# Layer-norm scalars, normalized y and the order of POOL's work in a fused three-layer graph network

## The chip, the cores and the metric

One core of one Trainium2 chip runs the whole program. The time is that of the device, in microseconds (us), of one execution. The engines are TensorE (PE in the rows), VectorE (DVE), ScalarE (ACT), GpSimd (POOL) and SyncE (SP, which issues the transfers).

## The reference

128 inputs of 64 nodes with 256 features, and an adjacency matrix for each:

```
h = relu(layernorm(x))                       # no gain, no offset
for l in 0, 1, 2:
    scores = leaky(h @ a_i + (h @ a_j).T + attn_b, 0.2), -inf where adj + eye == 0
    u  = h + softmax(scores) @ h
    hn = layernorm(u) * g1 + beta1
    y  = hn + gelu(hn @ W1 + b1) @ W2 + b2   # 256 -> 1024 -> 256
    h  = layernorm(y) * g2 + beta2
x = x + h
r = relu(layernorm(x))
out = x + r + r @ (wl_0 + wl_1) + sum over neighbours of bias[adj]
```

## The kernel before, in words

The rows of x (8192 of them) are cut into 16 groups of 512 rows, held as four tiles of 128 rows x 256 (R = 4). A unit is one group in one layer, 48 in all. `ORDER` gives the layer of each unit; it starts with 0000111021202, goes through 012 in the middle (units 15 to 35 are seven such triples) and ends with 002011112222. Every engine runs `body(j)` for j from -3 to 50, with a chunk loop c = 0 to 7 in it. In `body(j)` the names are `now` = unit j, `w` = unit j+1, `s` = j+2, `e` = j+3, `v` = j-1, `a2` = j-2, `a3` = j-3. We call `body(j)` with its eight chunks a slot.

In a slot TensorE does, for chunk c, the first product of `now` (L1035, six matmuls into one of HELD = 3 buffers ps_h), then small work, then the second product three chunks back (L1048). The small work is the transposes of the attention weights of `w` at c == 0, the mix of `w` at c == 1 (L1090, into ps_a), the spread of `s` at c == 2 (L1118), and for the last map L1103 and L1135. First product c may not overwrite its buffer before VectorE has made act_lo of chunk c - 3.

ScalarE does, per chunk, Gelu in place (L681) and act_hi (L685). In between, at c == 3, it writes h of `w` from ps_a (L673 for two tiles, L708 for the other two, L714 for h_hi), at c == 4 the exponentials of `s` (L725, with two table loads), and at c == 5 the normalized y of `v`, called xn (L730; xn is the tile y itself). Entry of a new group (L661) is at c == 1 and 2, the last norm (L744, L748) at c == 2.

VectorE does act_lo (L977), the attention sums of `s` (L852), the statistics (bn_stats, bn_aggr into mv), var and neg_mean from mv (L834, L835), y of `v` at c == 3 from ps_f and hb (L878), h_lo at c == 5 (L904), the masks of a new group there too when `e` is a layer-0 unit (L933, L936), and softmax's sums at c == 6.

POOL does rstd = var ** -0.5 and shift = -mean * rstd (L538, L540) for each of the layer norms (U for u, Y for y, IN for the entry, LAST), hb = h * g1 (L588) and hb + c1 (L604, c1 = beta1 + b2), x = xn * g2 + beta2 (L622, L626), x_again = x + beta2 of the last layer (L571), and diag for the spread (L555).

All engines work through their own queue in order and wait on semaphores. The single tile h is guarded on ScalarE's side by

```
act.wait_ge(u_rstd, w.done(2, 2))
wait(act, hg_ready, w.done(R))        # products h*g1 of all units up to now
wait(act, h_lo_ready, w.done(1))
```

and a Gelu that is queued behind h waits with it.

Of the kernel before, what the change touches and what calls it, by code (L numbers as in the profile page):

```python
# [120 lines left out]
def gnn_block(nc, x, adj, adjt_g, attn_w, attn_b, w1, b1, w2, b2, g1, g1_row, beta1, beta1_row, g2, beta2, wl, lab, out):  # L121
# [7 lines left out]
    with ctx:  # L129
# [380 lines left out]
        def _(pool):  # L510
# [25 lines left out]
            def scale_and_shift(ln, done, value):  # L536

                nc.gpsimd.tensor_tensor(rstd[:, ln, :], var[:, ln, :], half[:, :], ALU.pow).then_inc(done, 1)  # L538
                pool.wait_ge(done, value)
                nc.gpsimd.tensor_tensor(shift[:, ln, :], neg_mean[:, ln, :], rstd[:, ln, :], ALU.mult).then_inc(done, 1)  # L540

            def enter(e):
                if e.starts():
                    n = e.group()
                    pool.wait_ge(in_var, n * 2 + 2)

                    wait(pool, in_ready, (n - 1) * R)
                    scale_and_shift(LN_IN[e.group() % 2], in_rstd, n * 2 + 1)
# [9 lines left out]
            def body(j):  # L558
# [5 lines left out]
                if j == -2:  # L564
                    enter(e)
                if v.ends():
# [5 lines left out]
                if a2.ends() and now.there():  # L572
                    g = a2.group()
                    pool.wait_ge(last_var, g * 2 + 2)
                    scale_and_shift(LN_LAST, last_rstd, g * 2 + 1)
                if w.there():

                    pool.wait_ge(u_var, w.done(2, 2))
                    scale_and_shift(LN_U, u_rstd, w.done(2, 1))
                if j == -1:  # L580
                    spread_sums(s)
                    enter(e)
                    pool.wait_ge(rows_in, 16 * 5)
                if w.there():
                    pool.wait_ge(h_ready, w.done(R, R))
                    wait(pool, y_ready, upto(v, 2))
                    for r in range(R):
                        nc.gpsimd.tensor_tensor(hb[w.j % 2][:, r, :], h[:, r, :], g1_r[:, w.p, :], ALU.mult).then_inc(hg_ready, 1)  # L588
                if v.there():
                    pool.wait_ge(y_var, v.done(2, 2))  # L590
                    scale_and_shift(LN_Y, y_rstd, v.done(2, 1))
                if a2.ends() and not now.there():
                    g = a2.group()
                    pool.wait_ge(last_var, g * 2 + 2)
                    scale_and_shift(LN_LAST, last_rstd, g * 2 + 1)
# [5 lines left out]
                if w.there():  # L601
# [6 lines left out]
                if v.there():  # L608
# [9 lines left out]
                    for r in range(R):  # L618
# [7 lines left out]
                        nc.gpsimd.tensor_tensor(to[:, r, :], to[:, r, :], rest(r), ALU.add).then_inc(x_ready, 1)  # L626

# [3 lines left out]
        def _(act):  # L631
# [32 lines left out]
            def body(j):  # L664
                a3, a2, v, now, w, s, e = (Unit(j + i) for i in (-3, -2, -1, 0, 1, 2, 3))
                for c in range(C):
# [59 lines left out]
                    if c == 5 and v.there():  # L726

                        act.wait_ge(y_rstd, v.done(2, 2))
                        for r in range(R):
                            nc.scalar.activation(xn[:, r, :], y[:, r, :], ACT.Identity, bias=shift[:, LN_Y, r:r + 1],  # L730
                                                 scale=rstd[:, LN_Y, r:r + 1]).then_inc(xn_ready, 1)
# [34 lines left out]
        def _(dve):  # L766
# [60 lines left out]
            def aggregate(ln, mv_done, mv_value, var_done, eps=EPS, scale=1.0):  # L827

                for r in range(R):
                    nc.vector.bn_aggr(mv[:, ln, r, :], stats[:, ln, r, :]).then_inc(mv_done, 1)
                dve.wait_ge(mv_done, mv_value)
                nc.vector.tensor_scalar(var[:, ln, :], mv[:, ln, :, 1], eps, scale, ALU.add, ALU.mult).then_inc(var_done, 1)  # L834
                nc.vector.tensor_scalar(neg_mean[:, ln, :], mv[:, ln, :, 0], -1.0, None, ALU.mult).then_inc(var_done, 1)  # L835

            def body(j):
                a3, a2, v, now, w, s, e = (Unit(j + i) for i in (-3, -2, -1, 0, 1, 2, 3))
                for c in range(C):
# [60 lines left out]
                    if c == 5 and w.there():  # L900
# [4 lines left out]
                                                       op0=ALU.mult, op1=ALU.subtract).then_inc(h_lo_ready, 1)  # L905
                    if c == 5 and a2.ends() and a2.group() == G - 1:
# [280 lines left out]
```

## Time and profile before

| | before |
|---|---|
| median of 3 runs | 1348.7 us (1348.41 to 1348.93) |
| profiled execution | 1348.55 us |
| its span | 1346.4 us |
| TensorE busy | 1271.3 us, 94% |
| VectorE busy | 1109.9 us, 82% |
| ScalarE busy | 1061.1 us, 79% |
| POOL busy | 880.3 us, 65% |

The span is from the first to the last instruction of the profiled execution; what lies outside it, 2.15 us, is launch and end. Busy shares are averages over the whole span. A row of a timeline gives the start, how long it took, engine, line, operation, what it writes and reads, the count of merged instructions, and in brackets the idle time of the engine just before it with what ended that.

### The profile page before, as it was taken

What the parts mean: (1) busy time and instruction counts of PE and PEld (TensorE: products, weight loads), DVE (VectorE), ACT (ScalarE), POOL (GpSimd) and SP (SyncE); (2) the same over time, 40 slices, a digit from 0 to 9 for tenths busy, and PEclk for the clock granted to TensorE, in tenths of its full rate; (3) what the DMA queues carried; (4) which work ended last, traced back from release to release, by engine and by line L of the source; (5) the groups of instructions that cost most, each with busy time, mean ns of one, the idle gap of its engine ahead of it and who ended that gap; (6) DMA issues with size and microseconds to landing.
All of it is one profiled execution on the core that took longest, in us unless ns stands there. A gap on an engine that the chain in (4) does not pass through costs nothing.

```text
span 1346.4 us, 25112 instructions
## 1 busy us (share of the span) xinstructions
PE 1271.3 (94%) x8496; PEld 884.4 (66%) x8496; DVE 1109.9 (82%) x3242; ACT 1061.1 (79%) x1735; POOL 880.3 (65%) x1153
## 2 busy tenths in 40 slices
PE   5799999989999999999999999999999999999995
PEld 4576666666666667676676767767676776776663
DVE  6888888888888889888888988888988778878655
ACT  3777877878788878878887888788978877777883
POOL 2655765775666856776676667658775775676662
PEclk9899999999999999999999999999999999999997
DMA  8211211213223222231322213123220311211133
GB/s 278 40 48 32 37 48 32 62 33 56 60 48 80 59 56 52 36 75 28 64 59 55 52 27 82 32 55 87 56 52 17 70 34 32 46 26 32 40 86 102
DMA packets 177679, 76.28 MB, mean 57 GB/s; under 512 B 146128, under 2 KB 173840, under 8 KB 177552
## 3 DMA queue, kind: packets, MB, share of 16 engines
q1 hardware_dynamic: 177552, 74.69, 24.3%
q8 instruction: 67, 1.10, 0.3%
q14 instruction: 60, 0.49, 0.1%
HBM read 32.72 MB, written 8.39 MB: 31 GB/s over the span
## 4 chain that ended last, share of the span: by engine, by line
PE 40%; ACT 21%; DVE 16%; POOL 9%; issue 9%; DMA 3%; SPq 0%; ACTq 0%; POOLq 0%; DVEq 0%
PE ps_h L1035 15%; PE ps_f L1048 15%; ACT ps_h L681 5%; DVE dots_junk L852 5%; PE ps_a L1090 4%; DVE act_lo L977 4%; ACT y L730 3%; ACT L681 2%; ACT L725 2%; DMA stage<-in_x 2%; ACT act_hi L685 2%; DVE stats L870 2%; PE ps_a L1135 2%; POOL rstd L538 2%; PE ps_t L1073 1%
## 5 line engine op out<-in xcount | busy, mean ns | idle before, releaser
L1035 PE MATMUL ps_h<-ht,w_hi 128*128 128x512 f16 x1536 | 458.1, 380 | 21.3 <-DVE act_lo L977 15.2
L1048 PE MATMUL ps_f<-w_hi,act_hi 128*128 128x256 f16 x1536 | 419.2, 273 | 14.7 <-DVE y L878 14.0
L1048 PE MATMUL ps_f<-w_hi,act_lo 128*128 128x256 f16 x1536 | 419.2, 273 | 0.0
L1048 PE MATMUL ps_f<-w_lo,act_hi 128*128 128x256 f16 x1536 | 419.2, 273 | 0.0
L681 ACT ACTIVATE ps_h<-ps_h,b_f 128x512 f32<-128x512 f32 x384 | 251.2, 654 | 168.1 <-PE ps_h L1035 166.6
L977 DVE SCALAR_TENSOR_TENSOR act_lo<-ps_h,act_hi 128x512 f16<-128x512 f32 x384 | 263.5, 686 | 131.6 <-ACT act_hi L685 127.8
L588 POOL TENSOR_TENSOR hb<-h,g_r 128x256 f32<-128x256 f32 x192 | 192.2, 1031 | 180.2 <-ACT h L708 180.2
L1035 PE MATMUL ps_h<-ht,w_lo 128*128 128x512 f16 x768 | 291.6, 380 | 0.0
L685 ACT ACTIVATE act_hi<-ps_h 128x512 f16<-128x512 f32 x384 | 229.3, 597 | 12.2
L1035 PEld LDWEIGHTS ps_h<-ht,w_hi 128*128 128x128 f16 x1536 | 147.3, 98 | 136.2 <-DVE act_lo L977 24.0
L538 POOL TENSOR_TENSOR rstd<-var,half 128x4 f32<-128x4 f32 x128 | 134.2, 1048 | 118.2 <-DVE neg_mean L835 118.2
L1048 PEld LDWEIGHTS ps_f<-w_hi,act_hi 128*128 128x128 f16 x1536 | 150.6, 98 | 70.0 <-issue 23.7
L1048 PEld LDWEIGHTS ps_f<-w_lo,act_hi 128*128 128x128 f16 x1536 | 150.5, 98 | 51.1 <-issue 0.3
L1048 PEld LDWEIGHTS ps_f<-w_hi,act_lo 128*128 128x128 f16 x1536 | 150.5, 98 | 17.6
L604 POOL TENSOR_TENSOR hb<-hb,c_r 128x256 f32<-128x256 f32 x192 | 151.6, 819 | 0.2
L1035 PEld LDWEIGHTS ps_h<-ht,w_lo 128*128 128x128 f16 x768 | 75.2, 98 | 90.9 <-issue 0.6
L852 DVE CUSTOM_DVE_ANT_0 dots_junk<-xs,attn_r,attn_b_r 128x256 f32<-128x256 f32 x192 | 123.0, 641 | 10.0 <-POOL xs L626 7.8
L852 DVE CUSTOM_DVE_ANT_0 dots_junk<-xs,attn_r 128x256 f32<-128x256 f32 x192 | 124.6, 649 | 0.0
L626 POOL TENSOR_TENSOR xs<-xs,beta_r 128x256 f32<-128x256 f32 x128 | 101.0, 789 | 10.0
L730 ACT ACTIVATE y<-y,shift,rstd 128x256 f32<-128x256 f32 x192 | 99.1, 589 | 9.0 <-POOL shift L540 9.0
L622 POOL TENSOR_TENSOR xs<-y,g_r 128x256 f32<-128x256 f32 x128 | 104.9, 819 | 0.0
L1090 PE MATMUL ps_a<-xs,pt 128*128 128x256 f32 x384 | 94.4, 389 | 6.6 <-ACT pt L704 6.3
(105 smaller groups left out, 1917.5 us busy)
## 6 DMA issues: line engine op xcount, KB each, us to landing
x_in<-in_x SPq DMA_DIRECT2D x16, 512.0 KB, 4.6
stage<-in_x SPq DMA_DIRECT2D x16, 512.0 KB, 3.9
out<-stage SPq DMA_DIRECT2D x32, 256.0 KB, 2.2
stage<-in_w SPq DMA_DIRECT2D x6, 1024.0 KB, 7.9
adjt_in<-in_adj_t SPq DMA_DIRECT2D x32, 128.0 KB, 3.3
adj_in<-in_adj SPq DMA_DIRECT2D x16, 128.0 KB, 2.6
attn_r<-in_attn_w SPq DMA_DIRECT2D x1, 768.0 KB, 5.2
ht<-h_hi SPq DMA_TRANSPOSE x48, 3.1
```

Source lines behind the costliest of these rows:

```text
L538: nc.gpsimd.tensor_tensor(rstd[:, ln, :], var[:, ln, :], half[:, :], ALU.pow).then_inc(done, 1)
L588: nc.gpsimd.tensor_tensor(hb[w.j % 2][:, r, :], h[:, r, :], g1_r[:, w.p, :], ALU.mult).then_inc(hg_ready, 1)
L604: nc.gpsimd.tensor_tensor(hb[w.j % 2][:, r, :], hb[w.j % 2][:, r, :], c1_r[:, w.p, :], ALU.add).then_inc(hb_ready, 1)
L622: nc.gpsimd.tensor_tensor(to[:, r, :], xn[:, r, :], g2_r[:, v.p, :], ALU.mult).then_inc(xg_ready, 1)
L681: nc.scalar.activation(held[:, :], held[:, :], ACT.Gelu, bias=b1_f[:, now.p, c:c + 1], scale=1.0 / (SA * SW)).then_inc(act_ready, 1)
L685: nc.scalar.activation(act_hi[:, c % RING, :], held[:, :], ACT.Copy, scale=SA).then_inc(act_hi_ready, 1)
L730: nc.scalar.activation(xn[:, r, :], y[:, r, :], ACT.Identity, bias=shift[:, LN_Y, r:r + 1], scale=rstd[:, LN_Y, r:r + 1]).then_inc(xn_read ...
L852: nc.vector.tensor_tensor_reduce(dots_junk[:, i, :], xs[X_OF[s.j]][:, r, :], attn_r[:, s.p, i, :], 1.0 / SA, attn_b_r[:, s.p:s.p + 1] if i ...
L977: nc.vector.scalar_tensor_tensor(out=act_lo[:, chunk % RING, :], in0=ps_h[(of.j * C + chunk) % HELD][:, :], scalar=SA, in1=act_hi[:, chunk ...
L1035: mm = nc.tensor.matmul(ps_h[(v.j * C + c) % HELD][:, :], a[:, v.p, k, c * P:(c + 1) * P], ht[v.j % 2][:, b, :, k, :], start=(k == 0 and n ...
L1048: mm = nc.tensor.matmul(ps_f[r // 2][:, r % 2, :], a[:, c % RING, r * P:(r + 1) * P], b[:, v.p, c, :], start=(c == 0 and r % 2 == 0 and n ...
L1090: mm = nc.tensor.matmul(ps_a[r // 2][:, r % 2, :], pt[:, r, :], xs[X_OF[w.j]][:, r, :], start=True, stop=True)
```

## The change

It has four parts. On POOL, `h * g1` of a unit is done one slot later than before: in `body(j)` for `now`, behind the shift of U for `w`, where before it was for `w` itself, behind h of `w`. Also on POOL, hb's sum with c1 goes from ahead of x's products to behind them, and x_again goes behind `h * g1`. The normalized y (xn) moves from ScalarE to VectorE, at the same c == 5, behind h_lo, as (y - mean) * rstd, so Y needs no neg_mean and no shift. And var (plus epsilon, with its scale) and neg_mean are made by POOL from mv, where VectorE made them.

```diff
+            def variance(ln, done, eps=EPS, scale=1.0):
+                nc.gpsimd.tensor_scalar(var[:, ln, :], mv[:, ln, :, 1], eps, scale, ALU.add, ALU.mult).then_inc(done, 1)
+
+            def scale_and_shift(ln, var_done, var_value, done, value, eps=EPS, scale=1.0):
+
+                variance(ln, var_done, eps, scale)
+                nc.gpsimd.tensor_scalar(neg_mean[:, ln, :], mv[:, ln, :, 0], -1.0, None, ALU.mult).then_inc(var_done, 1)
+                pool.wait_ge(var_done, var_value)
...
                 if w.there():
-                    pool.wait_ge(u_var, w.done(2, 2))
-                    scale_and_shift(LN_U, u_rstd, w.done(2, 1))
+                    pool.wait_ge(u_mv, w.done(R, R))
+                    scale_and_shift(LN_U, u_var, w.done(2, 2), u_rstd, w.done(2, 1), eps=EPS * SA ** 2)
...
-                if w.there():
-                    pool.wait_ge(h_ready, w.done(R, R))
-                    wait(pool, y_ready, upto(v, 2))
+                if now.there():
+                    pool.wait_ge(h_ready, now.done(R, R))
+                    wait(pool, y_ready, a2.done(2, 2))
                     for r in range(R):
-                        nc.gpsimd.tensor_tensor(hb[w.j % 2][:, r, :], h[:, r, :], g1_r[:, w.p, :], ALU.mult).then_inc(hg_ready, 1)
+                        nc.gpsimd.tensor_tensor(hb[now.j % 2][:, r, :], h[:, r, :], g1_r[:, now.p, :], ALU.mult).then_inc(hg_ready, 1)
...
                 if v.there():
-                    pool.wait_ge(y_var, v.done(2, 2))
-                    scale_and_shift(LN_Y, y_rstd, v.done(2, 1))
+                    pool.wait_ge(y_mv, v.done(R, R))
+                    variance(LN_Y, y_var)
+                    pool.wait_ge(y_var, v.done(1, 1))
+                    nc.gpsimd.tensor_tensor(rstd[:, LN_Y, :], var[:, LN_Y, :], half[:, :], ALU.pow).then_inc(y_rstd, 1)
...
-                if w.there():
-                    pool.wait_ge(hg_ready, w.done(R, R))
-                    for r in range(R):
-                        nc.gpsimd.tensor_tensor(hb[w.j % 2][:, r, :], hb[w.j % 2][:, r, :], c1_r[:, w.p, :], ALU.add).then_inc(hb_ready, 1)
...
                         nc.gpsimd.tensor_tensor(to[:, r, :], to[:, r, :], rest(r), ALU.add).then_inc(x_ready, 1)
+
+                if now.there():
+                    pool.wait_ge(hg_ready, now.done(R, R))
+                    for r in range(R):
+                        nc.gpsimd.tensor_tensor(hb[now.j % 2][:, r, :], hb[now.j % 2][:, r, :], c1_r[:, now.p, :], ALU.add).then_inc(hb_ready, 1)
...
-                    if c == 5 and v.there():
-
-                        act.wait_ge(y_rstd, v.done(2, 2))
-                        for r in range(R):
-                            nc.scalar.activation(xn[:, r, :], y[:, r, :], ACT.Identity, bias=shift[:, LN_Y, r:r + 1],
-                                                 scale=rstd[:, LN_Y, r:r + 1]).then_inc(xn_ready, 1)
...
-                dve.wait_ge(mv_done, mv_value)
-                nc.vector.tensor_scalar(var[:, ln, :], mv[:, ln, :, 1], eps, scale, ALU.add, ALU.mult).then_inc(var_done, 1)
-                nc.vector.tensor_scalar(neg_mean[:, ln, :], mv[:, ln, :, 0], -1.0, None, ALU.mult).then_inc(var_done, 1)
...
+                    if c == 5 and v.there():
+
+                        dve.wait_ge(y_rstd, v.done(1, 1))
+                        for r in range(R):
+                            nc.vector.tensor_scalar(xn[:, r, :], y[:, r, :], mv[:, LN_Y, r, 0:1], rstd[:, LN_Y, r:r + 1],
+                                                    ALU.subtract, ALU.mult).then_inc(xn_ready, 1)
```

The first place is POOL's queue in slot 21, a layer-0 slot in the middle. Before, from x_again on (stage_1 is x_again's buffer; the first rstd and shift are those of U, the second those of Y; x_1 is x of the last layer):

```order
L571 TENSOR_TENSOR stage_1<-stage_1,beta_r 128x256 x4
L538 TENSOR_TENSOR rstd<-var,half 128x4
L540 TENSOR_TENSOR shift<-neg_mean,rstd 128x4
L588 TENSOR_TENSOR hb<-h,g_r 128x256 x4
L538 TENSOR_TENSOR rstd<-var,half 128x4
L540 TENSOR_TENSOR shift<-neg_mean,rstd 128x4
L604 TENSOR_TENSOR hb<-hb,c_r 128x256 x4
L622 TENSOR_TENSOR x_1<-y,g_r 128x256
L626 TENSOR_TENSOR x_1<-x_1,stage_1 128x256
```

POOL's queue of the changed kernel in the same slot, from U's var to the first of x (three more pairs of x and then L635, hb's sum, follow):

```order
L537 TENSOR_SCALAR var<-mv 128x4
L542 TENSOR_SCALAR neg_mean<-mv 128x4
L544 TENSOR_TENSOR rstd<-var,half 128x4
L546 TENSOR_TENSOR shift<-neg_mean,rstd 128x4
L588 TENSOR_TENSOR hb<-h,g_r 128x256 x4
L594 TENSOR_TENSOR stage_1<-stage_1,beta_r 128x256 x4
L537 TENSOR_SCALAR var<-mv 128x4
L599 TENSOR_TENSOR rstd<-var,half 128x4
L626 TENSOR_TENSOR x_1<-y,g_r 128x256
L630 TENSOR_TENSOR x_1<-x_1,stage_1 128x256
```

The product hb<-h,g_r stands in the same place of the list, but it reads the h of the slot before, so that ScalarE's next h now comes after it and not before it; x_again is behind it, and hb's sum has left the stretch.

VectorE's queue in the same slot before, from the act_lo of chunk 2 (act_lo is written once per chunk; L832 and the two rows behind it are Y's):

```order
L977 SCALAR_TENSOR_TENSOR act_lo<-ps_h2,act_hi 128x512
L832 BN_AGGR mv<-stats 128x2 x4
L834 TENSOR_SCALAR var<-mv 128x4
L835 TENSOR_SCALAR neg_mean<-mv 128x4
L977 SCALAR_TENSOR_TENSOR act_lo<-ps_h0,act_hi 128x512
L904 SCALAR_TENSOR_TENSOR h_lo<-h,h_hi 128x1024
L933 TENSOR_TENSOR adj_f<-adj_in,delta 128x256
L936 TENSOR_SCALAR off4<-adj_f 128x256
L977 SCALAR_TENSOR_TENSOR act_lo<-ps_h1,act_hi 128x512
```

and VectorE's queue of the changed kernel there:

```order
L982 SCALAR_TENSOR_TENSOR act_lo<-ps_h2,act_hi 128x512
L835 BN_AGGR mv<-stats 128x2 x4
L982 SCALAR_TENSOR_TENSOR act_lo<-ps_h0,act_hi 128x512
L903 SCALAR_TENSOR_TENSOR h_lo<-h,h_hi 128x1024
L909 TENSOR_SCALAR y<-y,mv,rstd 128x256 x4
L938 TENSOR_TENSOR adj_f<-adj_in,delta 128x256
L941 TENSOR_SCALAR off4<-adj_f 128x256
L982 SCALAR_TENSOR_TENSOR act_lo<-ps_h1,act_hi 128x512
```

Here var and neg_mean are gone, and the four tiles of xn (y<-y,mv,rstd) have come between h_lo and the act_lo of chunk 4.

## Rows read from the trace of the kernel before

**Rows 1.** The page: its head, and busy time by engine.

```profile
span 1346.4 us, 25112 instructions
PE 1271.3 (94%) x8496; PEld 884.4 (66%) x8496; DVE 1109.9 (82%) x3242; ACT 1061.1 (79%) x1735; POOL 880.3 (65%) x1153
```

**Rows 2.** Waits: engine, line, releaser, total us, times, longest.

```profile
POOL hb L588 <- ACT h L708: 180.2, 47, 6.8
...
ACT h L673 <- POOL shift L540: 37.1, 23, 6.8
...
PE ps_h L1035 <- DVE act_lo L977: 15.2, 24, 1.6
...
PE ps_f L1048 <- DVE y L878: 14.0, 16, 1.8
```

**Rows 3.** Busy time in four slots: stretch, us, busy (count) by engine.

```profile
core 0: us, PE busy (x) PEld busy (x) DVE busy (x) ACT busy (x) POOL busy (x), PEclk, DMA share, GB/s
167.91:193.84 25.93, 24.43 (x165) 16.77 (x163) 21.45 (x58) 19.54 (x32) 17.16 (x22) 1.00 0.21 50
573.59:600.75 27.16, 27.16 (x193) 19.72 (x191) 23.72 (x69) 21.87 (x37) 18.31 (x25) 1.00 0.30 76
600.75:624.86 24.11, 24.11 (x166) 16.98 (x164) 21.29 (x60) 19.80 (x34) 17.64 (x24) 1.00 0.20 45
624.86:653.12 28.26, 26.61 (x174) 17.46 (x172) 23.09 (x68) 24.21 (x41) 18.98 (x25) 1.00 0.25 36
```

**Rows 4.** Groups by line and form on POOL: busy us, mean ns.

```profile
L588 POOL TENSOR_TENSOR hb<-h,g_r 128x256 f32<-128x256 f32 x192 | 192.2, 1031 | 180.2 <-ACT h L708 180.2
...
L604 POOL TENSOR_TENSOR hb<-hb,c_r 128x256 f32<-128x256 f32 x192 | 151.6, 819 | 0.2
L538 POOL TENSOR_TENSOR rstd<-var,half 128x4 f32<-128x4 f32 x128 | 134.2, 1048 | 118.2 <-DVE neg_mean L835 118.2
...
L571 POOL TENSOR_TENSOR stage<-stage,beta_r 128x256 f32<-128x256 f32 x64 | 44.4, 725 | 27.3 <-DMA stage<-in_x 27.3
...
L540 POOL TENSOR_TENSOR shift<-neg_mean,rstd 128x4 f32<-128x4 f32 x128 | 33.1, 259 | 10.0
```

**Rows 5.** Timeline of TensorE: two stalls, and two first products of the layer-0 slot's end.

```profile
559.12 0.27 PE L1048 MATMUL ps_f<-w_hi,act_hi 128*128 128x256 f16 x1 [0.92 <-DVE y L878]
...
622.25 0.59 PE L1035 MATMUL ps_h<-ht,w_hi 128*128 128x512 f16 x2
...
624.86 0.59 PE L1035 MATMUL ps_h<-ht,w_hi 128*128 128x512 f16 x2
...
638.65 0.27 PE L1048 MATMUL ps_f<-w_hi,act_hi 128*128 128x256 f16 x1 [0.93 <-DVE y L878]
```

**Rows 6.** Timeline of ScalarE in the layer-0 slot: h, and xn.

```profile
613.07 1.00 ACT L673 ACTIVATE h<-ps_a,shift,rstd 128x256 f32<-128x256 f32 x2
...
623.34 2.06 ACT L730 ACTIVATE y<-y,shift,rstd 128x256 f32<-128x256 f32 x4
```

**Rows 7.** Timeline of VectorE: off in an early slot, then the layer-0 slot.

```profile
266.68 0.29 DVE L936 TENSOR_SCALAR off<-adj_f 128x256 f32<-128x256 f32 x1
...
609.09 0.37 DVE L832 BATCH_NORM_AGGREGATE mv<-stats 128x2 f32<-128x6 f32 x4
...
617.58 1.22 DVE L904 SCALAR_TENSOR_TENSOR h_lo<-h,h_hi 128x1024 f16<-128x1024 f32 x1
618.71 0.95 DVE L933 TENSOR_TENSOR adj_f<-adj_in,delta 128x256 f32<-128x256 int32 x1
619.70 0.70 DVE L936 TENSOR_SCALAR off<-adj_f 128x256 f32<-128x256 f32 x1
620.32 0.68 DVE L977 SCALAR_TENSOR_TENSOR act_lo<-ps_h,act_hi 128x512 f16<-128x512 f32 x1
...
623.47 0.69 DVE L977 SCALAR_TENSOR_TENSOR act_lo<-ps_h,act_hi 128x512 f16<-128x512 f32 x1 [0.71 <-ACT act_hi L685]
```

**Rows 8.** Timeline of POOL in the layer-0 slot: x_again, U's rstd and shift.

```profile
607.88 2.77 POOL L571 TENSOR_TENSOR stage<-stage,beta_r 128x256 f32<-128x256 f32 x4 [0.96 <-DMA stage<-in_x]
610.62 1.01 POOL L538 TENSOR_TENSOR rstd<-var,half 128x4 f32<-128x4 f32 x1
611.71 0.20 POOL L540 TENSOR_TENSOR shift<-neg_mean,rstd 128x4 f32<-128x4 f32 x1
```

More of the change, by code:

```diff
@@ L565, in body @@
                     enter(e)
+                if a2.ends() and now.there():
+                    g = a2.group()
+                    pool.wait_ge(last_mv, g * R + R)
+                    scale_and_shift(LN_LAST, last_var, g * 2 + 2, last_rstd, g * 2 + 1, scale=SL ** -2)
+                if w.there():
+                    pool.wait_ge(u_mv, w.done(R, R))
+                    scale_and_shift(LN_U, u_var, w.done(2, 2), u_rstd, w.done(2, 1), eps=EPS * SA ** 2)
+                if j == -1:
+                    spread_sums(s)
+                    enter(e)
+                    pool.wait_ge(rows_in, 16 * 5)
+                if now.there():
[3 more added lines that the diff above has]
+                        nc.gpsimd.tensor_tensor(hb[now.j % 2][:, r, :], h[:, r, :], g1_r[:, now.p, :], ALU.mult).then_inc(hg_ready, 1)
                 if v.ends():
@@ L571, in body @@
                         nc.gpsimd.tensor_tensor(x_again[:, r, :], x_again[:, r, :], beta2_r[:, L - 1, :], ALU.add).then_inc(x_again_ready, 1)
[L572 to L575, printed above, removed]
-                if w.there():
-                    pool.wait_ge(u_var, w.done(2, 2))
-                    scale_and_shift(LN_U, u_rstd, w.done(2, 1))
[L580 to L583, printed above, removed]
-                if w.there():
-                    pool.wait_ge(h_ready, w.done(R, R))
-                    wait(pool, y_ready, upto(v, 2))
-                    for r in range(R):
-                        nc.gpsimd.tensor_tensor(hb[w.j % 2][:, r, :], h[:, r, :], g1_r[:, w.p, :], ALU.mult).then_inc(hg_ready, 1)
                 if v.there():
-                    pool.wait_ge(y_var, v.done(2, 2))
-                    scale_and_shift(LN_Y, y_rstd, v.done(2, 1))
+                    pool.wait_ge(y_mv, v.done(R, R))
+                    variance(LN_Y, y_var)
+                    pool.wait_ge(y_var, v.done(1, 1))
+                    nc.gpsimd.tensor_tensor(rstd[:, LN_Y, :], var[:, LN_Y, :], half[:, :], ALU.pow).then_inc(y_rstd, 1)
                 if a2.ends() and not now.there():
                     g = a2.group()
-                    pool.wait_ge(last_var, g * 2 + 2)
-                    scale_and_shift(LN_LAST, last_rstd, g * 2 + 1)
+                    pool.wait_ge(last_mv, g * R + R)
+                    scale_and_shift(LN_LAST, last_var, g * 2 + 2, last_rstd, g * 2 + 1, scale=SL ** -2)
                 if j == -1:
@@ L905, in body @@
                                                        op0=ALU.mult, op1=ALU.subtract).then_inc(h_lo_ready, 1)
+                    if c == 5 and v.there():
+                        dve.wait_ge(y_rstd, v.done(1, 1))
+                        for r in range(R):
+                            nc.vector.tensor_scalar(xn[:, r, :], y[:, r, :], mv[:, LN_Y, r, 0:1], rstd[:, LN_Y, r:r + 1],
+                                                    ALU.subtract, ALU.mult).then_inc(xn_ready, 1)
                     if c == 5 and a2.ends() and a2.group() == G - 1:
```

17 lines of the change are left out of this document (7 added, 10 removed).

## The prediction

> **What bounds the kernel now.** I read the page first. TensorE is busy for 94% of the span, and VectorE stands at 82%, ScalarE at 79%, POOL at 65% [rows 1]. So nothing but TensorE's idle time can be won, and anything that makes TensorE wait is lost at full price. The waits say what ends TensorE's idle time once the pipeline runs: 15.2 us wait for act_lo and 14.0 us for y, both from VectorE [rows 2]. ScalarE's waits for POOL's shift are 37.1 us, and POOL itself waits 180.2 us for ScalarE's h [rows 2]. This last figure is the one that the change is about: POOL stands idle between U's shift and the h that it multiplies.
>
> The busy time by slot comes next [rows 3]; the granted clock of TensorE is 1.00 in each, the 2.4 GHz level, so the clock plays no part. A slot is one body(j), one unit; in the middle of the order the units come as layers 0, 1, 2 in turn, seven times over, and such a triple takes 79.53 us (two stalls of equal kind, 559.12 and 638.65 [rows 5]). The layer-2 slot (573.59 to 600.75) and the layer-0 slot (600.75 to 624.86) have no idle TensorE at all; the layer-1 slot (624.86 to 653.12) has 28.26 - 26.61 = 1.65 us; a slot of the early stretch (167.91 to 193.84) has 25.93 - 24.43 = 1.50 us. ScalarE is busy for 19.80 of the 24.11 us of the layer-0 slot and VectorE for 21.29. That slot is the shortest, so it has the least room for a late result.
>
> **The change, part by part.**
>
> *The product h*g1 on POOL (L588).* Before, POOL does it right behind h of the same unit. Now the four products for unit `now` stand behind U's shift of unit `w` and ahead of h of `w`. The tile h is single, and ScalarE's wait ahead of h at c == 3 asks for hg_ready of all units up to `now`. So ScalarE's h, and every Gelu queued behind it, now waits for var, neg_mean, rstd, shift and four products, where it waited for rstd and shift. Price of four products: between 4 x 0.725 = 2.9 us, what the same shape takes for x_again, and 4 x 1.03 = 4.1 us, the mean of L588 now [rows 4]. In the new place VectorE has few operations with two SBUF operands beside them, so I take 3.3, nearer to the lower row.
>
> *var and neg_mean on POOL.* The trace has no tensor_scalar of POOL on 128x4. The nearest is shift, a 128x4 product, at 0.26 us each; rstd, the power, at 1.05 is the upper bound [rows 4]. Two of them at 0.25 are 0.5 us, at the bound 2.1. VectorE loses the same two small operations ahead of y, so this edit alone moves little.
>
> *Layer-0 slot, worked out.* Before: U's mv ends at 609.09 + 0.37 = 609.46 [rows 7]; POOL is in x_again until 610.65 and ends shift at 611.91 [rows 8]; ScalarE starts h at 613.07, behind its own entry work [rows 6]. After: x_again is behind the products, so POOL is free. U's mv I take 0.9 later, at 610.4: ScalarE comes out of the slot before late by its own h, has 2.06 us back (below), and the attention sums of VectorE get shorter as x is ready earlier. The bounds for it are 0 and 1.9. Then 0.5 + 1.3 (rstd and shift, 610.62 to 611.91) + 3.3 gives h at 615.5, 2.4 us later than 613.07.
>
> Behind h stand h_hi, h_lo, and new on VectorE at c == 5 the four tiles of xn, and only then (in a slot that masks a new adjacency) adj_f, off and act_lo of chunk 4 [rows 7].
>
> *xn on VectorE.* It leaves ScalarE 2.06 us per slot (the row at 623.34 [rows 6]). On VectorE the nearest form is off, a tensor_scalar on 128x256: 0.29 us at 266.68 and 0.70 at 619.70 [rows 7]. Four cost between 1.2 and 2.8 us. POOL takes xn tile by tile, so it starts its products beside the later ones; I take two at each price, 2.0. The Trainium skill, SBUF — State Buffer, section on SBUF's two separate sides, states that VectorE and GpSimd share one port pair as an exclusive lock held for a whole instruction. The two prices of off agree with a lock. By that rule alone all but the first tile would wait for a POOL product, and the sum would be that of the rival "lock" below.
>
> So act_lo of chunk 4, which ended at 620.32 + 0.68 = 621.00, ends 2.4 + 2.0 = 4.4 us later, at 625.4. TensorE's first product of chunk 7 (L1035, 622.25 [rows 5]) needs it, because three ps_h buffers are held. It starts 3.1 us late. The other gate is act_lo of chunk 5, which ended at 624.16 for the product at 624.86: 2.4 later makes 626.6, 1.7 us late, less than the 3.1 and covered by it. Layer-0 slot: +3.1.
>
> *Layer-1 slot.* h and xn are later in the same way, but 1.65 us of TensorE's idle time goes: y waited for the attention sums, which no longer run against POOL's x, and var and neg_mean are gone ahead of y. I take +0.2; the bounds are -1.65 (the idle gone and nothing new) and +2. *Layer-2 slot:* it holds 27.16 us of TensorE work, the longest, so the delay fits behind the last map's products: 0, bound +1.5.
>
> *hb's sum last on POOL.* It is wanted by y at c == 3 of the next slot. POOL is busy for some 18 us of a slot [rows 3], and 4 x 0.82 = 3.3 us of sum (L604 [rows 4]), moved behind eight operations of about the same price, some 6.6 us, still end before that. It costs nothing; the cover is the time until y, and if it were gone y would be late by what the sum overruns. x is ready 3.3 us earlier, as it passes the sum. x_again's sums, moved behind the products, are wanted only with x's.
>
> **Sum.** Seven triples at 3.1 + 0.2 = 3.3 us: 23 us. The other 27 slots hold nine layer-0 units, each 3.1 less the 1.5 us that such slots idle already, 14.4 us, and 18 others at 0.2, 3.6 us: 18 us. Start and tail I put at nothing: two small operations more per statistic on POOL, two xn steps shorter on VectorE. 1348.55 (the profiled execution; its span is 1346.4, and the median of the runs 1348.7) + 23 + 18 = 1389.6, so **1390 us**.
>
> **The rivals.**
>
> *Hidden (faster).* The earlier attention sums bring U's mv forward by as much as the products cost, so h is not late, and the y and act_lo stalls go. For it: in the early stretch ScalarE sits idle ahead of h already, and the stalls there are VectorE's. Then 7 x 1.65 + 11 x 1.50 = 28 us could be had; with half of it the time is 1335. It decides where h's delay plus xn stays under 622.25 - 621.00 = 1.25 us in the layer-0 slot. Against it: the products alone cost 2.9.
>
> *Cheap.* The same mechanism with every price at its lower row: products 2.9, xn 1.2, U's mv unmoved. Then act_lo is 1.1 + 1.2 = 2.3 later, the layer-0 slot costs 1.05, the others give back a little: about 16 x 0.7 = 11 us, 1360.
>
> *Lock.* Products at 4.1 and xn at 2.8. Layer-0 slot 3.1 + 0.8 + 0.8 = 4.7, layer-1 slot 1.2, so 5.9 x 7 = 41; outside nine times 4.7 - 1.5 and eighteen times 0.7, also 41: 1431. VectorE's port conflict with POOL's x is the cause; the two prices of off speak for it; against it, POOL starts a product only once an xn tile is there, so the second tile has the port free. If in addition var and neg_mean cost as much as rstd, some 1.6 us per slot more, it passes 1460.
>
> *No effect.* ScalarE's freed 2.06 us and the late h cancel within 0.2% (2.7 us, which is about what a measurement of this kernel can tell from no change).
>
> **How the numbers follow.** Forecast as worked out (1365 to 1415) 0.53; lock 0.18; cheap 0.15; hidden 0.09; no effect 0.05. Slower is 0.53 + 0.18 + 0.15 = 0.86, same 0.05, faster 0.09. The range takes in cheap and lock with their neighbours: 1356 to 1436. It leaves out hidden, no effect, and the worst of lock.
>
> **What would show it.** Right: ScalarE's idle time ahead of h, ended by POOL's hb product, of the order of 2 to 3 us per slot, over 100 us in all in place of 37.1 for shift; POOL's 180.2 us wait for h gone; TensorE waiting for act_lo far more than 15.2 us, its wait for y near nothing; xn on VectorE between 0.29 and 0.70 us a tile; attention sums shorter. Wrong: if h waits for POOL but TensorE's waits stay near 30 us, the cover was larger than I found; if the waits for y grow instead, hb's sum or VectorE is the new bound.

## The result and the profile after

The changed kernel takes 1399.21 us (median of 4 runs, 1398.38 to 1402.9), against 1348.67 for the kernel before. The ratio is 1.038 (95% interval 1.0362 to 1.0399): slower by 50.5 us, where 41 were forecast. The profiled execution took 1399.31 us.

The head of the page after:

```profile
span 1397.5 us, 25015 instructions
...
PE 1292.1 (92%) x8496; PEld 894.7 (64%) x8496; DVE 1174.7 (84%) x3178; ACT 975.4 (70%) x1543; POOL 889.5 (64%) x1313
```

The span grew by 51.1 us. TensorE's idle time grew from 1346.4 - 1271.3 = 75.1 to 105.4 us [rows 1], that is by 30.3; its busy time grew by 20.8 for the same 8496 matmuls. The waits after (engine, line, releaser, total, times, longest) answer to [rows 2]:

```profile
POOL xs L626 <- DVE y L909: 79.0, 32, 3.7
...
ACT h L682 <- issue: 67.8, 30, 4.6
PE ps_h L1040 <- DVE act_lo L982: 61.5, 41, 3.9
...
ACT h L682 <- POOL hb L588: 15.8, 8, 3.6
...
ACT h L682 <- POOL shift L546: 7.4, 1, 7.4
...
PE ps_a L1140 <- ACT h L717: 6.2, 12, 0.8
```

POOL's 180.2 us for h is gone. ScalarE's wait ahead of h is 67.8 + 15.8 + 7.4 = 91.0 us where it was 37.1. "issue" there is time for which the view names no releaser; in the timeline below it ends as hb's product ends. TensorE waits 61.5 us for act_lo where it waited 15.2, and has no wait for y left. The wait for h ahead of the last map, which reuses ps_a, the buffer that h frees, grew from 1.9 to 6.2 us.

The layer-0 slot of the middle, 626.02 to 652.44, in the timelines of POOL, ScalarE, VectorE and TensorE; it answers to [rows 5 to 8]:

```profile
634.81 0.19 POOL L537 TENSOR_SCALAR var<-mv 128x4 f32<-128x4 f32 x1 [3.62 <-DVE mv L835]
635.08 0.23 POOL L542 TENSOR_SCALAR neg_mean<-mv 128x4 f32<-128x4 f32 x1
635.40 1.04 POOL L544 TENSOR_TENSOR rstd<-var,half 128x4 f32<-128x4 f32 x1
636.51 0.20 POOL L546 TENSOR_TENSOR shift<-neg_mean,rstd 128x4 f32<-128x4 f32 x1
636.66 2.97 POOL L588 TENSOR_TENSOR hb<-h,g_r 128x256 f32<-128x256 f32 x4
```

```profile
639.72 1.02 ACT L682 ACTIVATE h<-ps_a,shift,rstd 128x256 f32<-128x256 f32 x2 [1.28 <-issue]
```

```profile
634.36 0.37 DVE L835 BATCH_NORM_AGGREGATE mv<-stats 128x2 f32<-128x6 f32 x4
...
644.08 1.22 DVE L903 SCALAR_TENSOR_TENSOR h_lo<-h,h_hi 128x1024 f16<-128x1024 f32 x1 [1.21 <-ACT h_hi L723]
645.22 2.27 DVE L909 TENSOR_SCALAR y<-y,mv,rstd 128x256 f32<-128x256 f32 x4
647.41 0.94 DVE L938 TENSOR_TENSOR adj_f<-adj_in,delta 128x256 f32<-128x256 int32 x1
648.38 0.70 DVE L941 TENSOR_SCALAR off<-adj_f 128x256 f32<-128x256 f32 x1
649.00 0.68 DVE L982 SCALAR_TENSOR_TENSOR act_lo<-ps_h,act_hi 128x512 f16<-128x512 f32 x1
```

```profile
649.74 0.61 PE L1040 MATMUL ps_h<-ht,w_hi 128*128 128x512 f16 x2 [2.05 <-DVE act_lo L982]
```

Read it downward. POOL has waited 3.62 us idle for U's mv before it starts, and only then does var, neg_mean, rstd, shift and the four products. The products end at 639.63, and h starts at 639.72. h_lo, xn, the mask and act_lo of chunk 4 follow without a gap to 649.68, and TensorE's first product of chunk 7 starts at 649.74, 2.05 us late. Most slots have one stall of this kind; a layer-2 slot of the triples has 0.5 us ahead of the last map in its place.

Slots as in [rows 3], each from the first product of its chunk 0 to that of the next slot (three early ones, slots 3 to 5; then layer 2, 0 and 1 of a triple, slots 20 to 22):

```profile
123.67:150.94 27.27, 24.62 (x164) 16.75 (x165) 23.94 (x59) 17.63 (x28) 16.97 (x24) 1.00 0.13 25
150.94:181.62 30.68, 26.10 (x164) 17.54 (x165) 27.68 (x71) 21.36 (x34) 21.67 (x31) 0.94 0.10 18
181.62:206.59 24.97, 24.44 (x164) 16.85 (x163) 20.90 (x57) 16.25 (x25) 13.45 (x20) 1.00 0.29 53
598.20:626.02 27.82, 27.33 (x194) 19.64 (x192) 23.88 (x61) 19.65 (x31) 17.31 (x26) 1.00 0.25 63
626.02:652.44 26.42, 24.37 (x165) 16.82 (x163) 22.26 (x64) 20.04 (x33) 19.18 (x30) 1.00 0.19 44
652.44:682.53 30.09, 27.80 (x172) 18.02 (x172) 27.61 (x74) 20.92 (x34) 20.45 (x30) 0.94 0.29 62
```

The second and the last have a granted clock of 0.94. A closer look behind the last one's stall of 2.29 us, which ends at 676.51:

```profile
675.00:676.50 1.50, 0.00 (x0) 0.00 (x0) 1.50 (x4) 1.46 (x3) 1.43 (x2) 1.00 1.17 183
676.50:679.90 3.40, 3.39 (x9) 1.21 (x10) 2.80 (x5) 3.32 (x6) 3.23 (x5) 0.51 0.92 173
679.90:683.30 3.40, 3.40 (x23) 2.17 (x22) 3.40 (x8) 0.91 (x2) 3.40 (x5) 0.99 0.69 209
```

Right behind the idle stretch the granted clock is 0.51, the 1.2 GHz level, for 3.4 us. The same pair of matmuls takes 0.99 us there and 0.59 us behind it:

```profile
676.51 0.99 PE L1040 MATMUL ps_h<-ht,w_hi 128*128 128x512 f16 x2 [2.29 <-DVE act_lo L982]
...
682.53 0.59 PE L1040 MATMUL ps_h<-ht,w_hi 128*128 128x512 f16 x2
```

Between 178 and 1072 us the trace after has ten such stretches, the trace before one. Each takes up to 1.7 us from TensorE.

### The profile page after: what moved, and what is told of

Its sections match the earlier page's. It is cut to its first block and busy times, and to the rows that moved or that the text cites. A ratio compares the mean times of both kernels' runs of the same rounds, so it can differ in the third digit from the quotient of the medians.

```text
span 1397.5 us, 25015 instructions
## 1 busy us (share of the span) xinstructions
PE 1292.1 (92%) x8496; PEld 894.7 (64%) x8496; DVE 1174.7 (84%) x3178; ACT 975.4 (70%) x1543; POOL 889.5 (64%) x1313
## 5 line engine op out<-in xcount | busy, mean ns | idle before, releaser
L1040 PE MATMUL ps_h<-ht,w_hi 128*128 128x512 f16 x1536 | 465.2, 385 | 67.0 <-DVE act_lo L982 61.5
L1040 PE MATMUL ps_h<-ht,w_lo 128*128 128x512 f16 x768 | 296.2, 386 | 0.0
L537 POOL TENSOR_SCALAR var<-mv 128x4 f32<-128x4 f32 x128 | 37.5, 293 | 241.5 <-DVE mv L835 230.5
L635 POOL TENSOR_TENSOR hb<-hb,c_r 128x256 f32<-128x256 f32 x192 | 163.5, 880 | 0.1
L626 POOL TENSOR_TENSOR xs<-y,g_r 128x256 f32<-128x256 f32 x128 | 95.8, 749 | 79.0 <-DVE y L909 79.0
L588 POOL TENSOR_TENSOR hb<-h,g_r 128x256 f32<-128x256 f32 x192 | 145.8, 790 | 0.2 <-issue 0.2
L851 DVE CUSTOM_DVE_ANT_0 dots_junk<-xs,attn_r 128x256 f32<-128x256 f32 x192 | 116.7, 608 | 0.0
L851 DVE CUSTOM_DVE_ANT_0 dots_junk<-xs,attn_r,attn_b_r 128x256 f32<-128x256 f32 x192 | 110.4, 575 | 2.8 <-ACT xs L670 2.8
L682 ACT ACTIVATE h<-ps_a,shift,rstd 128x256 f32<-128x256 f32 x96 | 48.8, 558 | 91.1 <-issue 67.8
L877 DVE SCALAR_TENSOR_TENSOR y<-ps_f,hb 128x512 f32<-128x512 f32 x96 | 61.6, 683 | 56.7 <-PE ps_f L1053 56.3
```

Source lines behind the costliest of these rows:

```text
L588: nc.gpsimd.tensor_tensor(hb[now.j % 2][:, r, :], h[:, r, :], g1_r[:, now.p, :], ALU.mult).then_inc(hg_ready, 1)
L626: nc.gpsimd.tensor_tensor(to[:, r, :], xn[:, r, :], g2_r[:, v.p, :], ALU.mult).then_inc(xg_ready, 1)
L635: nc.gpsimd.tensor_tensor(hb[now.j % 2][:, r, :], hb[now.j % 2][:, r, :], c1_r[:, now.p, :], ALU.add).then_inc(hb_ready, 1)
L682: nc.scalar.activation(h[:, r, :], ps_a[r // 2][:, r % 2, :], ACT.Identity, bias=shift[:, LN_U, r:r + 1], scale=rstd[:, LN_U, r:r + 1]).th ...
L851: nc.vector.tensor_tensor_reduce(dots_junk[:, i, :], xs[X_OF[s.j]][:, r, :], attn_r[:, s.p, i, :], 1.0 / SA, attn_b_r[:, s.p:s.p + 1] if i ...
L877: nc.vector.scalar_tensor_tensor(out=y[:, 2 * i:2 * i + 2, :], in0=ps_f[i][:, :, :], scalar=1.0 / (SA * SW), in1=hb[v.j % 2][:, 2 * i:2 * ...
```

## The experiments

Each kernel was timed beside the kernel before; the ratios are to that. Two theories share the loss between the parts. "Queue": h stands behind POOL's products of the unit before, and all else follows; where the products are out of the way, the loss is gone. The rival: VectorE, with xn ahead of act_lo, is what TensorE waits for, and moving the products helps little. Lines without a sign in the diffs did not change; most of those are left out, and some lines of the larger edits too.

**Products first (e1_products_first).** What is taken away is what h waits for, not the wait.

```diff
+                if now.there():
+                    pool.wait_ge(h_ready, now.done(R, R))
...
                 if w.there():
                     pool.wait_ge(u_mv, w.done(R, R))
...
-                if now.there():
-                    pool.wait_ge(h_ready, now.done(R, R))
```

> The changed kernel with one move: POOL's four products h*g1 of the running unit go from behind U's shift to ahead of the last norm's and U's scalars, behind diag. Theory (queue): h on ScalarE is late because it waits for these products. POOL sits idle for 1.7 to 3.6 us ahead of U's var there, the products take about 3.0, so h comes some 3 us earlier in the slot, TensorE's 61.5 us wait for act_lo mostly goes, the 3.4 us stretches at the lower clock that follow the stalls go with it, and the time falls below that of the kernel before: 1325 to 1345 us. Rival (port): the loss comes from xn on VectorE beside POOL's x, 2.26 us for four tiles; then the products' place matters little and the time stays above 1380.

Measured: 1333.68 us, ratio 0.9896 (0.9881 to 0.9912). 65 us come back, more than the change had cost: the kernel is 1.0% faster than the one before. ScalarE's wait ahead of h is ended by shift alone:

```profile
ACT h L682 <- POOL shift L546: 17.2, 9, 7.4
```

```profile
PE ps_h L1040 <- DVE act_lo L982: 25.2, 24, 3.2
```

Theory "queue" holds: the time is in its range, TensorE waits 25.2 us for act_lo in place of 61.5, one half-speed stretch is left between start and tail in place of ten, and in the layer-0 slots of the triples h starts 12.3 us into the slot, as in the kernel before, where the changed kernel had 13.7.

**xn behind act_lo of chunk 4 (e2_xn_behind_act_lo).** The block with the four tensor_scalar moves from behind h_lo to behind the act_lo statement of the same c.

```diff
-                    if c == 5 and v.there():
-                        dve.wait_ge(y_rstd, v.done(1, 1))
-                        for r in range(R):
-                            nc.vector.tensor_scalar(xn[:, r, :], y[:, r, :], mv[:, LN_Y, r, 0:1], rstd[:, LN_Y, r:r + 1],
-                                                    ALU.subtract, ALU.mult).then_inc(xn_ready, 1)
...
                                                        op1=ALU.subtract).then_inc(act_lo_ready, 1)
+                    if c == 5 and v.there():
+                        dve.wait_ge(y_rstd, v.done(1, 1))
+                        for r in range(R):
+                            nc.vector.tensor_scalar(xn[:, r, :], y[:, r, :], mv[:, LN_Y, r, 0:1], rstd[:, LN_Y, r:r + 1],
+                                                    ALU.subtract, ALU.mult).then_inc(xn_ready, 1)
```

> The changed kernel with xn on VectorE moved from ahead of the act_lo of chunk 4 to right behind it. Rival (port, or xn's place): the 2.26 us of xn are what TensorE waits for at chunk 7, so up to 2.2 us of each slot come back, 1300 to 1340 us. Theory (queue): act_lo of chunk 4 is then in time but xn now delays the softmax sums and act_lo of chunk 5 on the same engine by as much as before, and the first product of the next slot waits instead; h is as late as in the changed kernel. The stall moves from chunk 7 to chunk 0 and the time falls by 0 to 15 us, 1385 to 1399.

Measured: 1391.63 us, 1.0323 (1.0308 to 1.0339); 7.6 us better than the changed kernel, as "queue" said. How it did so is worth a look:

```profile
span 1390.2 us, 25015 instructions
...
PE 1275.6 (92%) x8496; PEld 887.0 (64%) x8496; DVE 1190.6 (86%) x3178; ACT 976.2 (70%) x1543; POOL 897.9 (65%) x1313
```

The stall for act_lo moved for the most part from chunk 7 to chunk 0 of the next slot, as forecast. TensorE is idle for 114.6 us, 9.2 more than in the changed kernel, and busy for 16.5 less. Its mean granted clock is 0.995 against 0.981, with one half-speed stretch in place of ten between the start and the tail. The stalls for act_lo are more (55 against 41) but none is longer than 2.2 us, where the changed kernel had up to 3.9. This holds for the profiled execution. The other three had mean clocks of 0.985, 0.991 and 0.986 and took 1391.4 to 1391.8 us, no longer than the 1392.0 of the profiled one: where the clock was lower, the time was not, so the 7.6 us are not shown to be the clock's.

**Both (e3_both).** The two diffs above in one kernel.

> Both moves at once: products ahead of U's scalars, xn behind the act_lo of chunk 4. Theory (queue): with h in time there is room for xn at either place, so this is within 0.4% of the run with the products first alone. Rival (port): a gain of 1% or more over that run.

Measured: 1315.97 us, 0.9765 (0.975 to 0.978), the fastest kernel of the study: 2.35% faster than the kernel before. It is 1.3% faster than the products first alone, so here the rival's number came out: once h is in time, xn's place ahead of act_lo is the next stall.

```profile
PE ps_h L1040 <- DVE act_lo L976: 8.7, 20, 0.8
```

**xn back on ScalarE (e4_xn_on_scalar).** VectorE's block goes out, ScalarE's old one comes back, and POOL makes Y's neg_mean and shift again.

```diff
-                    variance(LN_Y, y_var)
-                    pool.wait_ge(y_var, v.done(1, 1))
-                    nc.gpsimd.tensor_tensor(rstd[:, LN_Y, :], var[:, LN_Y, :], half[:, :], ALU.pow).then_inc(y_rstd, 1)
+                    scale_and_shift(LN_Y, y_var, v.done(2, 2), y_rstd, v.done(2, 1))
...
+                    if c == 5 and v.there():
+                        act.wait_ge(y_rstd, v.done(2, 2))
+                        for r in range(R):
+                            nc.scalar.activation(xn[:, r, :], y[:, r, :], ACT.Identity, bias=shift[:, LN_Y, r:r + 1],
+                                                 scale=rstd[:, LN_Y, r:r + 1]).then_inc(xn_ready, 1)
...
-                    if c == 5 and v.there():
-                        dve.wait_ge(y_rstd, v.done(1, 1))
```

> The changed kernel with xn back on ScalarE at c == 5 (POOL makes Y's neg_mean and shift again); products still behind U's shift. Theory (queue): h stays late by some 3 us of products, so ScalarE's idle time ahead of h stays near 90 us; VectorE's act_lo of chunk 4 has 2.26 us less ahead of it, and the gate becomes act_lo of chunk 5 behind h, worth about 0.5 us a slot: 1340 to 1365 us, between the two kernels or near the one before. Rival (port): all of the loss goes, at or below 1348.

Measured: 1514.25 us, 1.1232 (1.1211 to 1.1253). Both expectations were off by over 140 us. What they left out is a ring, a chain of work that comes back to itself once per slot:

```profile
POOL xs L624 <- ACT y L737: 241.6, 32, 8.1
...
POOL x L624 <- ACT y L737: 72.3, 14, 6.4
```

On ScalarE, xn stands behind h, three Gelus and the exponentials with their table loads. It needs none of them; it only shares their queue. Behind xn the ring has two branches to VectorE's attention sums of the next slot. One goes through POOL's x, the other through the next Gelu, act_hi and act_lo, which stand ahead of the sums in VectorE's queue; in the slot at 648 us they end within 0.2 us of each other, and the chain that the trace follows back takes the second. From there it goes through the sums, U's statistics behind them, POOL's scalars for U and its products, and h. The late x has a second price: the sums run beside it and take 0.81 us each, against 0.59 in the changed kernel, 1.7 us over the eight of a slot. A slot of that ring:

```profile
614.44:645.55 31.11, 26.92 (x171) 17.29 (x172) 24.20 (x62) 22.76 (x38) 18.90 (x30) 1.00 0.19 35
```

31.11 us where TensorE has 26.92 of work. So xn on VectorE, right behind h_lo, was what kept the changed kernel from being much slower still.

**Scalars back on VectorE (e5_scalars_on_vector)** and **scalars alone on POOL (e6_scalars_alone).** e5 is the changed kernel with the two operations back in VectorE's `aggregate`; e6 is the kernel before with the two in POOL's `scale_and_shift`. Most of the edit of e5, which e6 makes the other way round (e5 also makes Y's neg_mean on VectorE again, which nothing reads now):

```diff
-                variance(ln, var_done, eps, scale)
-                nc.gpsimd.tensor_scalar(neg_mean[:, ln, :], mv[:, ln, :, 0], -1.0, None, ALU.mult).then_inc(var_done, 1)
...
+                dve.wait_ge(mv_done, mv_value)
+                nc.vector.tensor_scalar(var[:, ln, :], mv[:, ln, :, 1], eps, scale, ALU.add, ALU.mult).then_inc(var_done, 1)
+                nc.vector.tensor_scalar(neg_mean[:, ln, :], mv[:, ln, :, 0], -1.0, None, ALU.mult).then_inc(var_done, 1)
```

> The changed kernel with var and neg_mean made on VectorE again. In the changed kernel POOL's var and neg_mean take 0.6 us ahead of U's rstd, on VectorE the pair took 0.3, so h would be 0.3 us earlier, and y 0.3 later. Theory (queue; the scalars are a side matter): 1385 to 1405 us, within 1% of the changed kernel. Rival (the scalars carry a good part of the 3.8% loss): 1380 or less.

> The kernel before with var and neg_mean moved to POOL and nothing else. Theory (side matter): TensorE's waits for y were ended by VectorE's chain, which loses the pair (0.3 us), while h gets 0.3 us later with room for it: 1342 to 1352 us. Rival (the scalars cost): 1355 or more.

Measured: e5 1384.22 us, 1.0251 (1.0232 to 1.027), 1.2% less than the changed kernel; e6 1379.97 us, 1.0229 (1.0208 to 1.0249), 30 us slower than the kernel before, as its rival said. e5 fell by a hair's breadth outside its range, between the two theories, e6 by far: this part was no side matter. Where it bites, the kernel before shows in an early slot. First POOL's timeline, then pieces of the chain that the trace follows back from its end (start, us, what):

```profile
159.24 3.81 POOL L588 TENSOR_TENSOR hb<-h,g_r 128x256 f32<-128x256 f32 x4 [3.22 <-ACT h L708]
...
174.19 0.79 POOL L626 TENSOR_TENSOR xs<-xs,beta_r 128x256 f32<-128x256 f32 x1
...
185.19 3.81 POOL L588 TENSOR_TENSOR hb<-h,g_r 128x256 f32<-128x256 f32 x4 [3.22 <-ACT h L708]
```

```profile
166.34 2.06 ACT y L730 x4
...
170.21 1.59 DVE w_lo L785
...
177.98 1.34 DVE stats L870 x4
...
180.68 1.03 POOL rstd L538
...
182.47 0.55 ACT h L673
...
192.29 2.06 ACT y L730 x4
```

The slot is 25.93 us long [rows 3], and the chain takes 25.95 from xn at 166.34 to xn at 192.29: xn, a Gelu, act_lo, w_lo (a part of the weights), the attention sums, U's statistics, POOL's rstd and shift, h, three Gelus and the exponentials, and xn again. POOL is on it with rstd and shift alone, which end at 181.97 for the h that starts at 182.01. Its other work, from the products at 159.24 to the end of x at 174.98, has no gap in itself, but the sums that need the last of x start at 175.80, 0.8 us later. So this ring is the bound of the early slots. A path through the rest of POOL's queue lies 0.8 us behind it, and TensorE with 24.43 us of work 1.5.

var and neg_mean on POOL, 0.19 and 0.23 us with their gaps, make the way from U's mv to h 0.3 us longer, and that lies on the chain; they also put 0.6 us between the products and x, and that eats the 0.8 us first. In e6's trace, against the kernel before, the early slots 1 to 8 grew by 0.0 to 1.0 us, 0.5 on average, and the 21 slots of the triples by 0.4. There the chain does go through POOL's products, sum and x, where the kernel before had TensorE on it. In e6's trace ScalarE's wait for shift ahead of h is 70.1 us, where it was 37.1.

**Products first, xn on ScalarE (e8_products_first_xn_scalar).** The diffs of e1 and e4 in one kernel.

> Products h*g1 ahead of U's scalars, and xn on ScalarE; the rest as in the changed kernel. With the products behind U's shift xn on ScalarE gave 1514 us, since a ring runs through h, Gelu and the exponentials, xn, x, the attention sums, U's statistics, the products and h again. Theory (ring): taking 3 us of products out of it gives 1514 - 48 x 3 = 1370 us, 1350 to 1390, slower than before, because xn on ScalarE comes some 4 us later than on VectorE. Rival (all is the products' place): 1334 or less, as with xn on VectorE.

Measured: 1422.41 us, 1.0537 (1.0521 to 1.0553). The ring is confirmed in sign: 92 us come off 1514, but 89 us lie between this kernel and the one that differs by xn alone, with its scalars (1333.68). The time is 52 us above the 1370 worked out and 32 above the range.

**hb's sum ahead of x again (e10_sum_ahead).** The changed kernel with the sum's block moved up, from the end of POOL's body to ahead of x.

```diff
                     pool.wait_ge(c1_ready, 1)
+                if now.there():
+                    pool.wait_ge(hg_ready, now.done(R, R))
+                    for r in range(R):
+                        nc.gpsimd.tensor_tensor(hb[now.j % 2][:, r, :], hb[now.j % 2][:, r, :], c1_r[:, now.p, :], ALU.add).then_inc(hb_ready, 1)
```

> The changed kernel with hb's sum ahead of x on POOL again. POOL idles 1.8 to 3.7 us ahead of x until xn is there, so the sum of 3.3 us mostly fits in this idle time and x is late by up to 1.5 us; the attention sums then run beside x and not beside the sum. Theory (queue): the stall is at act_lo of chunk 4 and does not care, 1390 to 1410 us. Rival (x's place carries the change): 1430 or more.

Measured: 1412.93 us, 1.0473 (1.0453 to 1.0492), 1% slower than the changed kernel and 3 us above the range. So x ahead of the sum is a gain of about 14 us. POOL's idle time ahead of x, 79.0 us in 32 waits or 2.5 each, did not hold the whole sum of 3.3.

**Products alone (e14_products_alone).** The kernel before with `h * g1` and hb's sum taken for `now`, both left in the old places of POOL's body; scalars on VectorE, xn on ScalarE. Against the kernel before:

```diff
-                if w.there():
-                    pool.wait_ge(h_ready, w.done(R, R))
-                    wait(pool, y_ready, upto(v, 2))
+                if now.there():
+                    pool.wait_ge(h_ready, now.done(R, R))
+                    wait(pool, y_ready, a2.done(2, 2))
                     for r in range(R):
-                        nc.gpsimd.tensor_tensor(hb[w.j % 2][:, r, :], h[:, r, :], g1_r[:, w.p, :], ALU.mult).then_inc(hg_ready, 1)
+                        nc.gpsimd.tensor_tensor(hb[now.j % 2][:, r, :], h[:, r, :], g1_r[:, now.p, :], ALU.mult).then_inc(hg_ready, 1)
```

> The kernel before with one part of the change: the products h*g1 (and hb's sum, at its old place ahead of x) for the running unit, behind U's shift; scalars on VectorE and xn on ScalarE as before. Theory (ring): POOL's chain of the kernel before had no idle time from the products to x in the early slots, and TensorE's stalls there were its slack. With the products ahead of h the ring runs through products, h, Gelu and exponentials, xn on ScalarE, x, attention sums and U: some 30 us a slot, 1460 to 1520 us. Rival (late h alone, 3 us less the room it has): 1370 to 1410 us.

Measured: 1447.58 us, 1.0725 (1.0709 to 1.0741). 98 us slower, well above the rival and 12 us short of the ring's range. The one move that puts the products ahead of h costs twice what the whole change costs; the other parts together bring half of it back.

**All three moves (e13_all_three).** e3_both with e5's edit.

> Products ahead of U's scalars and xn behind the act_lo of chunk 4, as in the run that gave 1316 us, and var and neg_mean back on VectorE. Theory (POOL's 0.3 us a statistic lie in the chain to h): the same sign as in the changed kernel, where it gave 15 us, but TensorE is already at 96%, so 0 to 6 us: 1309 to 1316 us. Rival (VectorE at 89% is now the bound and pays for the pair): 1320 to 1335 us.

Measured: 1324.14 us, 0.9812 (0.9798 to 0.9827), slower than e3_both, and in the rival's range. VectorE is busy for 1220.4 of 1322.3 us there, 92%, against 1171.4 of 1314.2.

**xn one chunk later (e9_xn_later).** e3_both with another condition ahead of xn, in nearly all slots one chunk later.

```diff
-                    if c == 5 and v.there():
+                    if v.there() and c == (5 if shared(v) else 6):
```

> As the run with both moves (1316 us), with xn one chunk later still, behind the act_lo of chunk 5 (in the last unit it stays where it was). Theory (two gates): act_lo of chunk 4 and of chunk 5 are then both free of xn, but x comes 2 to 3 us later and the attention sums of the next slot wait for it: 1316 to 1335 us. Rival (only act_lo gates): 1300 to 1310 us.

Measured: 1448.61 us, 1.0733 (1.0717 to 1.0749), 133 us slower than e3_both, and in neither range. Behind act_lo of chunk 5, xn on VectorE stands behind ScalarE's exponentials again, through act_hi, and the ring of e4 is back:

```profile
POOL xs L626 <- DVE y L983: 247.4, 32, 8.7
```

In e3_both that wait is 67.5 us. Here the sums do wait for x as well (11.1 us in 14 waits). This fits the ring, and not "xn on ScalarE is slow": the engine is VectorE here.

**Products at the very front (e11_products_front).** e3_both with the products' block ahead of the entry norm's scalars, at the start of POOL's body.

```diff
                 a2, v, now, w, s, e = (Unit(j + i) for i in (-2, -1, 0, 1, 2, 3))
+                if now.there():
+                    pool.wait_ge(h_ready, now.done(R, R))
```

> As the run with both moves (1316 us), with the products at the very front of POOL's body, ahead of the entry's scalars and of diag. They fill the idle time ahead of diag (79 us in that run), but diag waits for them where the attention sums are early. Theory (queue): TensorE's spread at c == 2 has room of about 3 us, U's scalars come earlier in layer-1 slots: within 0.5% of 1316 us. Rival (diag is tight): 1335 us or more.

Measured: 1336.26 us, 0.9897 (0.9881 to 0.9914), 1.5% slower than e3_both; the rival's number. VectorE's busy time is 1237.4 us, 66 more than in e3_both for the same instructions. All of it is in the attention sums: 384 of them took 0.83 us each on average, against 0.66 in e3_both. The products now run beside them; that this makes the whole difference was not tried by itself.

## Why the prediction was right, and where it was not

*The forecast mechanism.* h queued on ScalarE behind POOL's products, TensorE stalling on act_lo of chunk 4 at chunk 7, y's stalls gone: all of it stands in the trace, and e1 took the loss away by moving the products alone. One sign came out smaller: ScalarE's idle time ahead of h is 91.0 us, not over 100, 1.9 a slot.

*Layer-0 slot, +3.1 forecast.* The seven of the triples grew by 2.8 us on average: 2.3 in two, 3.7 to 3.9 in the four where the clock fell, and the first (460.51 to 488.32) got 0.5 shorter. The terms: products 2.97 (3.3 taken), scalars with their gaps 0.6 (0.5 taken), xn 2.27 (2.0 taken), U's mv 634.73 - 626.02 = 8.7 us into the slot, as before, where I took it 0.9 later. So h came 1.4 us later in the slot and not 2.4, act_lo of chunk 4 came 3.4 later and not 4.4, and the stall is 2.05 and not 3.1. The term that was mis-sized is U's mv; the falls of the clock, 1.6 us where they came, filled up part of it.

*Layer-1 slot, +0.2:* measured -0.1, but as an average over slots that differ. Behind a layer-0 slot in which the clock fell it got 1.4 to 1.7 us shorter (three slots); behind one in which it did not it kept a stall of 2.2 to 2.3 us, the clock fell in it, and it grew by 1.6 to 1.8 (two slots). The two at either end of the stretch had +0.9 and -0.3. *Layer-2 slot, 0:* +0.7, of which 0.5 is the map's longer wait for h, which I had not seen. Sum of the seven triples: 23.9 us, forecast 23. This is luck in part: one term was too high, and two that were missing filled it up.

*The other 27 slots, 18 us:* 51.1 - 23.9 = 27.2 with start and tail, of which the time to the first product of slot 0 has 2.4 (41.83 against 39.39), forecast as nothing. This term was mis-sized, and in its parts more than in its sum. The nine layer-0 units took 10.5 us, forecast 14.4; the others took the rest, some 15, forecast 3.6. I tied the stall to the layer of the slot's unit. But the mask of a new adjacency, which stands ahead of act_lo of chunk 4, falls there into slots of other layers too: slots 4, 8 and 12, of layers 1, 2 and 2, grew by 4.7, 4.5 and 3.3 us, 1.7 of each by a fall of the clock. I also let the 1.5 us of idle time of an early slot pay for the new stall, where that slot had the length of the ring above. Slots 1 to 8 together grew by 16.3 us, though slot 5 got 1.0 shorter.

*var and neg_mean, "moves little":* wrong. It is 1.2% of the changed kernel (e5) and 2.3% by itself (e6). The price of the operations was right to 0.1 us; what failed was the step "what bounds the kernel now", which read only TensorE's idle time and did not look for the ring, on which POOL's rstd and shift lie in spite of its 65%.

*The rivals.* xn's 2.27 us lie between the 2.0 taken and the 2.8 of "lock". My reading of two tiles at each price was right in kind: in the slot above, the first two tiles took 0.41 us each, and the other two, which ran beside POOL's work on x, 0.82 and 0.88. The 1431 us of "lock" did not come. The Trainium skill, SBUF — State Buffer, section SBUF: two separate sides, states that VectorE and GpSimd lock each other out for a whole instruction where both need the shared port pair; the trace agrees as far as the two tiles beside POOL took twice as long. Two of the three conditions of "cheap" held, products at 2.97 and U's mv unmoved, and xn was not at its lower row. "Hidden" was not there in this order; e1 reached its 1335 once the products were moved, and not for its reason: U's mv ends 8.71 us into the layer-0 slot there too.

*The clock* was in no term: the prediction says that it plays no part, which was so in the slots read from the trace before. By e2's profiled execution against the changed kernel's it is worth about 16.5 us of TensorE's busy time for the same matmuls. How much of the 50.5 us it is stays open: a slot in which it fell is 1.6 us longer, but the stall in the next one is then up to 1.7 shorter, and e2's other executions took no longer at a lower mean clock. No kernel changed the clock alone.

What stays open: how the parts add, since they do not. Products alone cost 98 us, scalars alone 30, and the whole 50; xn alone on VectorE and x ahead of the sum alone were not run on the kernel before.

## What to carry to other kernels

Follow the ring, not the busiest engine: in a pipeline where each engine works in order, look for a chain through several queues that comes back to itself once per slot, and compare its length to the slot. An engine at 65% may still have a short piece on it, as POOL its rstd and shift, and then 0.3 us there count wherever the ring is the bound. Near that bound a second one may lie that the first tenths of a microsecond bring up. When an operation is moved, ask what it will stand behind that it does not need, as xn behind the exponentials, and fill an engine's idle time on the near side of the wait that it ends with: POOL idled 3.6 us and then did 3.0 us of products that had been ready all the time.

## What the runs showed of the hardware

In the trace after, the granted clock of TensorE fell to 0.51 for 3.4 us at a time behind stalls of 2.0 to 3.9 us. Not each stall of 2.0 to 2.3 us was followed by a fall: of the layer-0 slots with a stall of 2.05 or 2.06 us, those that start at 543.58, 710.36 and 1044.47 had one and those at 626.02 and 792.95 had none. In the profiled execution of e2, with stalls of up to 2.2 us for act_lo, more of them and 9 us more idle time in sum, it fell once between start and tail.

A tensor_scalar of VectorE on 128x256 float32, with two columns of scalars, took 0.41 us, and 0.82 to 0.88 us while POOL worked. An attention sum on 128x256 took 0.41 to 0.48 us alone and 0.93 beside POOL's x.
